# Graph attention in four layers on one core: row factors head by head, layer 2's constants loaded in its preparation, waits of the sync engine moved, x back in four parts

## What was changed

The row terms are kept in device memory head by head (`[heads, N]`, before `[NB, heads, P]`), so that a row of factors is one contiguous piece of a tile's length for each head; in `attend` all heads come in one DMA, and the second tile's load is issued after the first weights. In layer 2 the constants (`cj`, `ci`, `gwr`, `gate`, `coef`) live from the preparation on and are loaded there; the shifts are put in order from SBUF by the preparation's stores, where an extra pass through `brow` did it before; the row factors of later tiles are issued by the sync engine among the fifth to eighth block of the tile before theirs; the wait for `x_rows` comes after the third group of blocks; `coef`'s second copy is made by ScalarE during the first tile; and x comes back in four parts, for which layer 3's preparation waits part by part.

```diff
 def prepare
@@ sync
                 sp.dma_start(gate[:], pair["gate"].partition_broadcast(P)).then_inc(s_vec, 16)
+                pair["constants_in"](sp)
...
             if pair:
                 sp.wait_ge(s_rrow, 2 * FK)
                 for k in range(FK):
-                    sp.dma_start(brow[k * P:(k + 1) * P, :], boundt[:, k, :]).then_inc(s_out, 16)
                     sp.dma_start(krow[k * P:(k + 1) * P, :], boundt[:, FK + k, :]).then_inc(s_out, 16)
-                sp.wait_ge(s_out, 16 + 16 * 4 + 48 * FK)
+                for h in range(nh):
+                    sp.dma_start(pair["shifts"].rearrange("t (b g h n) -> (t b) h g n", b=IT2 // P, h=nh, n=R)[:, h],
+                                 boundt[h * NB % P:h * NB % P + NB, h * NB // P, :].rearrange("b (g n) -> b g n", n=R)
+                                 ).then_inc(s_out, 16)
+                sp.wait_ge(s_out, 16 + 16 * 4 + 32 * FK + 16 * nh)
@@ vector
-                link(dve.tensor_tensor(fi[:], fi_raw, all_M, ALU.add))
+                link(dve.tensor_tensor(fi[:].rearrange("p h b -> p b h"), fi_raw, all_M, ALU.add))
...
 def attend
@@ scalar
             def rows_in(it):
-                for h in range(nh):
-                    act.dma_start(rowf[:, it % 2, h, :].rearrange("p (b n) -> p b n", n=P),
-                                  layer["irow"][it * IB:(it + 1) * IB, h, :].partition_broadcast(P)
+                act.dma_start(rowf[:, it % 2], layer["irow"][:, it * IT:(it + 1) * IT].partition_broadcast(P)
+                              ).then_inc(s_rowf[it % 2], 16)
+                if nonzero:
+                    act.dma_start(raw[:, it % 2], layer["raw_row"][:, it * IT:(it + 1) * IT].partition_broadcast(P)
                                   ).then_inc(s_rowf[it % 2], 16)
...
             rows_in(0)
-            rows_in(1)
+            if not nonzero:
+                act.wait_ge(s_w, RING * nh)
+                rows_in(1)
...
                     if it == 0:
-                        act.wait_ge(s_rowf[0], 32 * nh)
+                        act.wait_ge(s_rowf[0], 32)
                         for k in range(UN):
                             signs(0, 0, k)
+                        rows_in(1)
...
 def attend_pairwise
@@ sync
...
             sp.dma_start(diff[KM - 1:KM, :, :, :].rearrange("p e g j -> p (e g) j"),
                          pair["one_row"].unsqueeze(0)).then_inc(s_one, 16)
-            sp.wait_ge(s_order, 16 * nh)
...
-            shift_in(0)
-            shift_in(1)
+            def rows_in(it, heads):
+                for h in heads:
+                    sp.dma_start(rowf[:, it % 2, h, :], layer["irow"][h, it * IT2:(it + 1) * IT2].partition_broadcast(P)
+                                 ).then_inc(s_rowf[it % 2], 16)
             for it in range(NIT2):
-                for k in range(TJ):
-                    slot_in(it, 0, k)
-                    aux_in(it, 0, k)
-                if 0 < it < NIT2 - 1:
-                    sp.wait_ge(s_b, it * NB * NCH + 16)
-                    shift_in(it + 1)
-                sp.wait_ge(s_xd, it + 1)
-                sp.dma_start(xr[:], x_rows[:, it * IB2:(it + 1) * IB2, :]).then_inc(s_xi, 16)
-                with sp.Fori(1, NT) as t:
+                for t in range(3):
+                    for k in range(TJ):
+                        slot_in(it, t, k)
+                        if it == 0 and t == 0 and k < 2:
+                            shift_in(k)
+                        aux_in(it, t, k)
+                        if t == 1 and it + 1 < NIT2:
+                            if it > 0:
+                                sp.wait_ge(s_w, it * NB * nh)
+                            rows_in(it + 1, range(2 * k, 2 * k + 2))
+                    if t == 1 and 0 < it < NIT2 - 1:
+                        shift_in(it + 1)
+                    if t == 2:
+                        sp.wait_ge(s_xd, it + 1)
+                        sp.dma_start(xr[:], x_rows[:, it * IB2:(it + 1) * IB2, :]).then_inc(s_xi, 16)
+                with sp.Fori(3, NT) as t:
...
-            sp.wait_ge(s_xo, 16 * NIT2)
-            sp.dma_start(x[:], x_rows).then_inc(s_xi, 16)
-            sp.wait_ge(s_xi, 16 * NIT2 + 16)
+            sp.wait_ge(s_pv, NIT2 * NB + TJ - 1)
+            for q in range(4):
+                if q == 2:
+                    sp.wait_ge(s_xo, 16 * NIT2)
+                sp.dma_start(x[:, q * NB // 4:(q + 1) * NB // 4, :], x_rows[:, q * NB // 4:(q + 1) * NB // 4, :]
+                             ).then_inc(pair["x_back"][q], 16)
@@ scalar
-            rows_in(0)
-            rows_in(1)
             for half in range(2):
                 differences(0, 0, 0, half, mine)
+            rows_in(0)
...
-                            if it + 1 < NIT2:
-                                act.wait_ge(s_w, it * NB * nh)
-                                rows_in(it + 1)
                         step(it, t, k)
+                        if it == 0 and k == 1:
+                            act.wait_ge(s_c2, 1)
+                            act.copy(coef[0:KD, 1, :, :], coef[0:KD, 0, :, :]).then_inc(s_c3, 1)
@@ vector
-            dve.tensor_copy(coef[0:KD, 1, :, :], coef[0:KD, 0, 0:1, :].broadcast_to([KD, G2, P])).then_inc(s_c2, 1)
@@ tensor
+                    if it == 1:
+                        pe.wait_ge(s_c3, 1)
...
 def build
+                def constants_in(sp):
...
-            l3 = dict(name="l3", nh=4, d=64, src=x, norm=True, w=a["w3"], jvec=a["u3"], ivec=a["v3"],
+            l3 = dict(name="l3", nh=4, d=64, src=x, norm=True, loads=s_x2, w=a["w3"], jvec=a["u3"], ivec=a["v3"],
```

## The computation

```python
h = relu(layernorm(x)); x = x + layer0(h, adj)   # 1 head, softmax over neighbours
h = relu(layernorm(x)); x = x + layer1(h, adj)   # two GAT layers of 4 heads, elu
h = relu(layernorm(x)); x = x + layer2(h, adj)   # 8 heads, pairwise term:
#   logits[i,j,h] = leaky(e_l[i,h] + e_r[j,h]) + gate * sum_f |c[i,f] - c[j,f]| * Wc[h,f]
#   masked by adj, softmax over j, then times h[j]
h = relu(layernorm(x)); x = x + layer3(h, adj)   # 4 heads, mask also drops zero scores, + projection of h
```

## The kernel as it stood

| what | us |
|---|---|
| median of 3 runs | 6562.44 (6561.47 to 6567.26) |
| the profiled execution's own time | 6559.96 |
| its span | 6558.3 |
| TensorE matmul busy | 5777.0 (88%) |
| VectorE busy | 4855.4 (74%) |
| ScalarE busy | 2790.8 (43%) |
| layer 2's attention, start and end | 2478 to 5520 |
| layer 3's preparation and attention | 5520 to 6558 |

### One profiled run, no edit

One profiled execution on the slowest core, in us unless ns is written; L12 is line 12 of the kernel. 1 busy time (PEld: TensorE's weight loads), 2 busy tenths in 40 slices (PEclk: granted clock), 3 DMA queues, 4 the chain that ended last, 5 costly groups with the idle time before them and its releaser, 6 DMA issues. The chain is left out here.

```text
span 6558.3 us, 101524 instructions
## 1 busy us (share of the span) xinstructions
PE 5777.0 (88%) x35603; PEld 3121.2 (48%) x35603; DVE 4855.4 (74%) x7410; ACT 2790.8 (43%) x4335; POOL 25.9 (0%) x50
## 2 busy tenths in 40 slices
PE   5998699995999965999999998999989997589898
PEld 3444122222222234767767676776767675222222
DVE  6766788875888865776767676777767775589897
ACT  2002011112111133555555555555555553478786
POOL 0000000000000000000000000000000000000000
PEclk8999899997999987999999999999999998799999
DMA  4552655544665535333343434334333332433333
GB/s 141 187 180 75 221 199 205 199 179 138 211 216 206 183 109 81 51 60 51 51 59 46 64 47 63 47 54 57 50 61 49 50 49 49 129 123 100 116 101 102
DMA packets 486731, 714.08 MB, mean 109 GB/s; under 512 B 36545, under 2 KB 411169, under 8 KB 478241
## 3 DMA queue, kind: packets, MB, share of 16 engines
q1 hardware_dynamic: 379850, 587.75, 36.8%
q10 hardware_dynamic: 100928, 52.44, 3.1%
q0 software_dynamic: 5760, 71.31, 2.8%
HBM read 609.70 MB, written 101.81 MB: 108 GB/s over the span
## 5 line engine op out<-in xcount | busy, mean ns | idle before, releaser
L1074 DVE SCALAR_TENSOR_TENSOR x<-l_att_rowf,j_part,x 128x512 f32<-128x512 f32 x2048 | 1520.7, 743 | 792.5 <-ACT x L989 792.5
L1159 PE MATMUL ps<-l_att_coef,l_att_diff 121*128 121x128 f32 x16384 | 1930.5, 279 | 176.2 <-DMA l_att_diff<-krow 72.1
L1159 PEld LDWEIGHTS ps<-l_att_coef,l_att_diff 121*128 121x128 f32 x16384 | 1881.4, 195 | 386.9 <-issue 354.6
L989 ACT ACTIVATE x<-ps 128x1024 f32<-128x1024 f32 x1024 | 1048.5, 1024 | 1274.9 <-PE ps L1159 1232.6
L1176 PE MATMUL ps<-x,l_att_aux 128*33 128x512 f32 x4096 | 928.9, 595 | 0.3 <-DVE x L1074 0.3
L1055 DVE TENSOR_SCALAR l_att_diff<-l_att_cj,l_att_ci 96x256 f32 (+1 forms) x2560 | 839.4, 345 | 0.0
L980 ACT ACTIVATE l_att_diff<-l_att_cj,l_att_nci 96x256 f32 (+1 forms) x1536 | 711.5, 496 | 38.8 <-issue 38.8
L651 DVE SCALAR_TENSOR_TENSOR l1a_att_w<-l1a_att_rowf,j_part,l1a_att_adj 128x1024 f32<-128x1024 f32 x512 | 622.0, 1280 | 104.1 <-PE ps L745 52.7
L651 DVE SCALAR_TENSOR_TENSOR l1b_att_w<-l1b_att_rowf,j_part,l1b_att_adj 128x1024 f32<-128x1024 f32 x512 | 622.1, 1280 | 101.6 <-PE ps L745 51.6
L767 PE MATMUL ps<-l_att_w,l_att_aux 128*64 128x512 f32 x2048 | 501.7, 614 | 165.5 <-DVE l_att_w L651 162.7
L651 DVE SCALAR_TENSOR_TENSOR l_att_w<-l_att_rowf,j_part,l_att_edges 128x1024 f32<-128x1024 f32 x512 | 623.7, 1280 | 16.2 <-DVE l_att_edges L644 10.8
(11 more groups left out here) (227 smaller groups left out, 3099.3 us busy)
## 6 DMA issues: line engine op xcount, KB each, us to landing
l_att_adj<-adj_t_dram SPq DMA_DIRECT2D x256, 512.0 KB, 3.4
l1a_att_adj<-adj_t_dram SPq DMA_DIRECT2D x128, 512.0 KB, 3.5
l1b_att_adj<-adj_t_dram SPq DMA_DIRECT2D x128, 512.0 KB, 3.6
l_att_diff<-less SPq DMA_DIRECT2D x128, 512.0 KB
l_att_aux<-aux SPq DMA_DIRECT2D x256, 132.0 KB, 5.7
l1a_att_arows<-adj_dram SPq DMA_DIRECT2D x16, 2048.0 KB, 9.4
less<-l1a_att_arows POOLq DMA_DIRECT2D x16, 2048.0 KB, 7.8
l1b_att_arows<-adj_dram SPq DMA_DIRECT2D x16, 2048.0 KB, 9.4
```

The source lines that it names most:

```text
L989: act.activation(w[:, k % 2, :, c * P:(c + 1) * P].rearrange("p h (g i) -> p g h i", i=R), ps[:, 2 * (c % 2):2 * (c % 2) + 2, :].rearrange ...
L1074: dve.scalar_tensor_tensor(rows, rowf[:, it % 2, h, :], knee[:, bass.ds(t * TJ + k, 1), h], rows, ALU.max, ALU.mult).then_inc(s_w, 1)
L1159: ins = pe.matmul(ps[:, 2 * (c % 2) + g // 4, col:col + P], diff[0:KM, e, c * CG + g, (k % 2) * P:(k % 2 + 1) * P], coef[:, it % 2, c * CG ...
```

## On the chip

Faster: a run takes 3.8% less time than it did.

The changed kernel takes 6313.37 us (6309.23 to 6318.2), 249.0 us less than the 6562.4 us of before; the ratio is 0.9619, with a 95% interval of 0.9603 to 0.9636. Its profiled execution spans 6316.4 us, 241.9 us less than the span of before. TensorE's busy time fell from 5777.0 to 5748.6 us, and its mean granted clock rose from 0.946 to 0.962; nearly all of the rest is waiting that went away.

A forecast was written before the change was run, and what follows sets the result against it. TensorE is busy 88% of the span, so gains lie in the joints where it stands still: 44 + 120 + 11 + 35 + 15 = 225 us, so 6338 us, 8 in 10 between 6280 and 6410.

The forecast's parts named there:

- Layer 2's tile changes: Seven tile changes of layer 2: TensorE's waits for ScalarE and late edges go, matmuls after stops speed up; 133 us, counted 120.
- Layer 2's start: Start of layer 2: of TensorE's 64.3 us wait for ScalarE's first differences about 20 stay, 44 us saved.
- Layer 3's attention: Layer 3: ScalarE's start gains about 18 us as half the bytes go first, later tile changes some 17; 35 us.
- The reload of x: Before layer 3's preparation: x reloaded in parts need no longer be waited for, 11 of 15 us saved.
- Layers 0 and 1: Layers 0 and 1: 15 us saved, added as an estimate.
- The strongest way to a slower kernel: Row factors on the sync engine's queue delay edges, some 40 us in each of seven tiles beyond the gain; 6600 us.

## Review

### Why the gain was forecast nearly in full, and which terms were mis-sized

The main cause of the measured outcome, 6562.4 to 6313.4 us, is that layer 2's seven tile changes no longer stop TensorE. From its first to its last bias matmul layer 2 took 2942.9 us before and 2807.6 after, 135.3 us of the 241.9 us by which the profiled spans differ. With the sync engine's early wait for the x rows and ScalarE's issue of the row factors both put back, and all else as changed, the stretch took 2942.6 us again, and the kernel 6449.97. The other four pieces of the gain, 107 us in all, are read from the two traces and were put back in part or not at all.

- **Layer 2's tile changes, forecast 120 us, measured 135.3.** The mechanism was read rightly: ScalarE held at its own DMA issues cost TensorE 31.2 us in six waits, edges issued late behind the wait for x rows cost 72.1 us in seven. The trace gives 103.4 us of idle time back, which is their sum, and 32.0 us of matmul time, since the granted clock fell to 0.50 after a stop. The forecast had 133 us by the same terms and then counted 120, without a reason for the 13 us that it took off; nothing came in the place of these waits. Put back alone, the early wait cost 102.6 us in that stretch and the issue on ScalarE 40.3. The Trainium skill, DMA: Bandwidth & Descriptors, section "Issuing engines are not separate DMA queues", says that starting DMAs from several engines saves only the sequencer's time for the start, which is usually small beside the DMA itself. Here that time, on an engine that TensorE waits for, was the cost: with the row factors issued by ScalarE, in pieces of 2 KB, it stood 6.63 us at the first tile change, and the kernel took 6356.33 us against 6313.37.

- **Layer 2's start, forecast 44 us, measured 34.5: this is the term that was taken too large.** Before, TensorE waited 64.3 us there for ScalarE's first differences: ScalarE got its constants 20.6 us after layer 2's first DMA issue and then stood 38.8 us at its sixteen row-factor issues. The forecast kept 20 us of that wait, named the stores of the shifts as what would fill it, and had no term for the loading of the first edges. The stores fitted beside VectorE's sums, and the preparation of layer 2 kept its length (104.5 us before, 104.8 after). The differences were now done 5.4 us (ScalarE's) and 12.9 us (VectorE's) after the first issue; TensorE then waited for the first edges, 29.8 us in all. With the row factors' 2 MB issued later, the first matmul came 21.6 us after the first issue and not 28.2, so these loads in flight account for 6.6 us, and most of the wait is the loading of the first edges itself. The kernel's time didn't move (6310.55 us), as the row factors then came later. The Trainium skill, DMA: Bandwidth & Descriptors, section "Queues, rings and completion order", states that each DMA engine takes turns between the queues that have work for it; the 6.6 us are in line with that, as in those 28.2 us the DMA engines spent 51% of their time on the sync engine's queue and 40% on ScalarE's. A term for the edges could have been read from the trace of before. At layer 2's first tile change the last load of edges that TensorE waited for was issued at 2942.09 us, and TensorE went on 12.5 us later, at 2954.62:

```profile
2942.09 0.29 SPq L928 DMA_DIRECT2D l_att_diff<-krow  x1
```

- **Layer 3's attention, forecast 35 us, measured 47.9.** The size of the start was right (18 forecast, 16.8 measured: ScalarE's first cast came 22.8 us after its first issue, before 39.6), but by luck, as the reason given, that half the bytes go first, does not carry it: with the second tile's rows issued at once again the cast came after 22.2 us and the kernel took 0.9614 of the time of before, against 0.9619 for the change. The tile changes gave 31 us (47.9 less 16.8), where 17 were forecast. In the trace of before ScalarE had stood at its issues three times, 56.9 us at the start and so 32.6 us at two tile changes; the forecast counted about as much as the first of the two, 17.2 us. The row shows ScalarE's wait in layer 3 before (line waited for, total us, times, longest):

```profile
ACT l_att_adj L555 <- issue: 89.5, 3, 56.9
```

With one DMA for each head, eight for a tile as before, but 4 KB pieces, an issue at the first tile change took 0.36 to 0.78 us, where six of eight had taken 1.42 to 6.12 with pieces of 512 bytes, and the kernel took 0.9618 of the time of before. By elimination it is the length of the pieces; short pieces alone were not put back.

- **The reload of x, forecast 11 us, measured 9.7.** The next preparation starts 17.1 us after the last contraction and not 29.5, 12.4 us sooner, and 2.6 us are lost again as its vectors land behind x: VectorE waited 3.99 us for them, 1.37 before.

- **Layers 0 and 1, forecast 15 us as an estimate, measured 15.1.** No working stood behind the 15, so the fit is luck. The first weights of layer 1's two attention phases came 22.8 and 22.9 us after the first row-factor issue before, 11.1 and 10.4 after, 24.2 us sooner in all; from first to last weights the two phases took 1500.7 us before and 1509.5 after, which gave 8.8 us back. Why they took longer is open.

The strongest way to a slower kernel, that row factors on the sync engine's queue would hold up the edges, did not come: the edges are asked for two blocks ahead, and TensorE's wait for them at tile changes is zero. The errors, -15.3, +9.5, -12.9, +1.3 and -0.1 us (forecast less measured), cancel in part and leave the sum of 225 us 17.5 us short of the 242.5 in the traces; by the medians, 249.0 us, it is 24.0 us short. (6562.4 less 225 is 6337.4; the forecast says 6338.)

### What to carry to other kernels

Look at what an engine that issues DMAs is doing when it is held: a wait or an issue at a tile boundary delays everything behind it in program order, and where TensorE sets the pace such a stop is paid as idle time (103.4 us in layer 2) and again, for about a third of that, as matmuls at the lower clock (32.0 us). Put the wait for a late result behind the loads that the next blocks need, and give issues to an engine that has nothing urgent behind them. When a start is shortened, ask which load ends it next before counting what is saved.

### What the runs showed of the hardware that was not expected

- The length of the contiguous pieces changed the time of an issue much in one place and little in another. Eight issues of 512 KB in 4 KB pieces held ScalarE 1.28 us at layer 3's first tile change (17.16 before, with 512-byte pieces); eight issues of 256 KB in 2 KB pieces still held it 6.63 us in layer 2 (7.65 with 512-byte pieces). Both have 1024 pieces (eight DMAs to 128 partitions), so their number alone doesn't explain it. What does is open.
- Loads to few partitions in short pieces kept the DMA engines busy and moved little. With no row factors in flight, TensorE's wait for the first edges of layer 2 (512 KB to 16 partitions and twice 128 KB to 8 partitions) ended only 19.6 us after the last of their issues, while the adjacency loads of 512 KB to 128 partitions elsewhere in the kernel land in a median of 3.5 us. From layer 2's first issue to its first bias matmul in that run, all but 3 of 2397 packets were under 2 KB, the sync engine's queue took 84% of the DMA engines' time, and 92 GB/s were moved. From layer 3's first row-factor issue to its first cast, in the run with one DMA for each head in 4 KB pieces, 724 of 2256 packets were under 2 KB, the DMA engines were busy 94% of the time, and 331 GB/s were moved. Whether the length of the pieces or the few partitions make the difference was not tried.
